# A two-layer metaformer block: constants in one array, two groups loaded first, and the steps of the pipeline placed in half slots

**Profiler page.** One profiled execution on the slowest core, in us unless ns is written; L12 is line 12 of the kernel. 1 busy time (PEld: TensorE's weight loads), 2 busy tenths in 40 slices (PEclk: granted clock), 3 DMA queues, 4 the chain that ended last, 5 costly groups with the idle time before them and its releaser, 6 DMA issues.

```text
span 736.2 us, 9889 instructions
## 1 busy us (share of the span) xinstructions
PE 562.1 (76%) x3650; PEld 268.4 (36%) x3650; DVE 432.7 (59%) x842; ACT 389.1 (53%) x466; POOL 253.8 (34%) x216
## 2 busy tenths in 40 slices
PE   2644864864697878797887778797788788898996
PEld 1242342334333423353333434352344433333442
DVE  3255546476655665666856766756755756575622
ACT  2214422721484656564773557564774467477662
POOL 2021432153133343426343442516242423452324
PEclk9999955975598978999999979898999999999998
DMA  4601400502160117002340118002430117022050
GB/s 66 102 1 43 89 0 3 130 1 59 36 153 1 31 29 175 14 1 74 89 99 2 31 45 186 1 3 72 99 75 1 32 47 169 1 77 55 1 131 28
DMA packets 29374, 41.47 MB, mean 56 GB/s; under 512 B 13328, under 2 KB 20624, under 8 KB 29328
## 3 DMA queue, kind: packets, MB, share of 16 engines
q1 hardware_dynamic: 28688, 38.75, 23.0%
q0 software_dynamic: 640, 2.10, 0.9%
HBM read 38.22 MB, written 2.62 MB: 55 GB/s over the span
## 4 chain that ended last, share of the span: by engine, by line
PE 53%; DVE 25%; ACT 8%; issue 7%; POOL 6%; DMA 0%; SPq 0%; POOLq 0%; DVEq 0%; ACTq 0%
PE hP L865 16%; PE yP L881 14%; PE sA L791 3%; PE sA L777 3%; DVE nacc L1166 3%; PE sA L804 3%; PE sA L798 3%; ACT H L708 2%; PE sC L894 2%; POOL stat_b L512 2%; DVE xcen_b L993 2%; PE sA L753 2%; DVE YW L1210 2%; DVE xnrm L993 2%; PE sA L788 2%
## 5 line engine op out<-in xcount | busy, mean ns | idle before, releaser
L708 ACT ACTIVATE H<-hP,b 128x1024 f32<-128x1024 f32 x192 | 211.3, 1114 | 118.6 <-PE hP L865 117.8
L865 PE MATMUL hP<-xT,w 128*64 128x512 f16 x1536 | 217.5, 410 | 1.6 <-ACT H L708 1.6
L881 PE MATMUL yP<-H,w 128*64 128x512 f32 x768 | 206.5, 620 | 5.1 <-DVE YW L1210 5.0
L570 POOL TENSOR_TENSOR ACC<-ACC,YW 128x512 f32<-128x512 f32 x96 | 132.5, 1387 | 180.2 <-DVE YW L1210 180.1
L865 PEld LDWEIGHTS hP<-xT,w 128*64 128x64 f16 x1536 | 83.7, 116 | 126.9 <-issue 75.3
L1210 DVE SCALAR_TENSOR_TENSOR YW<-yP,b,WB 128x512 f32<-128x512 f32 x96 | 71.2, 744 | 51.1 <-PE yP L881 51.1
L881 PEld LDWEIGHTS yP<-H,w 128*64 128x64 f32 x768 | 54.3, 143 | 47.2 <-issue 16.0
L1166 DVE SCALAR_TENSOR_TENSOR nacc<-PAD,taps,nacc 128x528 f32<-128x528 f32 x56 | 53.6, 958 | 1.5
L535 POOL TENSOR_TENSOR stat_n<-stat_n,neg_half 128x8 f32<-128x8 f32 x8 | 13.2, 1648 | 105.1 <-DVE stat_n L1110 105.1
L723 PE MATMUL sA<-ident,xsplit_b 128*128 128x128 f16 x64 | 8.1, 306 | 53.5 <-DVE xsplit_b L1000 53.5
L777 PE MATMUL sA<-Vs,proj 128*32 128x128 f32 x128 | 20.5, 399 | 35.0 <-DVE Vs L1094 35.0
(11 more groups left out here) (144 smaller groups left out, 741.7 us busy)
## 6 DMA issues: line engine op xcount, KB each, us to landing
WB<-w_scratch SPq DMA_DIRECT2D x128, 256.0 KB, 5.2
X<-in_x SPq DMA_DIRECT2D x8, 256.0 KB, 8.4
out<-X POOLq DMA_DIRECT2D x8, 256.0 KB, 2.8
H<-in_L_ffn_W SPq DMA_DIRECT2D x2, 512.0 KB, 6.8
H<-in_L_ffn_W SPq DMA_DIRECT2D x2, 256.0 KB, 4.2
w<-in_L_ffn_W SPq DMA_DIRECT2D x1, 512.0 KB, 5.3
w_scratch<-wTs SPq DMA_DIRECT2D x16, 32.0 KB, 1.8
w<-in_L_ffn_W SPq DMA_DIRECT2D x1, 256.0 KB, 4.5
```

The lines of the kernel that those rows point to most:

```text
L570: pool.tensor_tensor(ACC[ACC_OF[m]][:, cols], ACC[ACC_OF[m]][:, cols], YW[:, u % 4, :], ALU.add).then_inc(summed, 1)
L708: nc.scalar.activation(H[:, s % RING, :], hP[s % 2][:, :], ACT.Gelu, bias=b1[l][:, e * ch + c:e * ch + c + 1], scale=1.0 / WS)\
L865: mm = nc.tensor.matmul(hP[s % 2][b * C:(b + 1) * C, hf * HALF:(hf + 1) * HALF], w1[l][:, sp, w, b * C:(b + 1) * C], xT[l][g % 2][:, hf * ...
L881: mm = nc.tensor.matmul(yP[hf][a * C:(a + 1) * C, :], w2[l][:, (2 * j + a) * ch + c, :], H[:, (2 * ch * j + 2 * c + a) % RING, hf * HALF:( ...
```

**Timings so far.**

| | before |
|---|---|
| median of 3 runs | 736.46 us |
| the profiled execution, its own time | 737.98 us |
| its span in the profile | 736.2 us |
| PE busy (matmul) | 562.1 us, 76% |
| DVE busy | 432.7 us, 59% |
| ACT busy | 389.1 us, 53% |
| POOL busy | 253.8 us, 34% |
| hidden products, L865, with 1536 instructions | 217.5 us |
| output products, L881, with 768 instructions | 206.5 us |
| Gelu, L708, with 192 instructions | 211.3 us |
| ACT table loads, 28 at L592 and 28 at L708 | 35.9 us each |
| first and last Gelu start | 64.3 us, 724.2 us |

**Computes.**

```python
x = x + _L0_conv_ref(_ln_c(x), ...)        # state-space mixer
t = _to_tokens(x)
t = t + _L0_ffn_ref(_ln_t(t), ...)         # experts, hidden 128
x = _from_tokens(t, x)
x = x + _L1_conv_ref(_ln_c(x), ...)        # 3x3 divisive normalisation
t = _to_tokens(x)
t = t + _L1_ffn_ref(_ln_t(t), ...)         # experts, hidden 256

# _L0_conv_ref, per image of L = 256 tokens
xbcdt = u @ W_in
dt = softplus(xbcdt[..., 160:] + dt_bias)
KV = einsum('bls,blhp->bhsp', B_ssm, V * (dt * -exp(A_log))[..., None])
y = einsum('bls,bhsp->blhp', C_ssm, KV) + V * D_param
y = (y - mean(y)) / sqrt(var(y) + 1e-05) * ln_gamma + ln_beta
out = y @ W_out

# _L1_conv_ref
norm_pool = 1 / sqrt(Pk + Ps + (beta + 1e-6))   # Pk: 8x8 mixing of x*x, Ps: 3x3 neighbours of x*x
out = x * norm_pool * gamma_outside + beta_outside

# both expert stages: 8 experts, the two largest gates weigh the outputs, every expert is computed
for e in range(8):
    h = gelu(xf @ W1[e] + b1[e], approximate=False)
    out = out + w_dense[:, e:e + 1] * (h @ W2[e] + b2[e])
```

**Modification.** The 25 small and large parameter arrays are laid out on the host as one array of constants (`consts`, 128 rows, in a first part and a rest) and four weight arrays, and are loaded by six transfers in place of about fifty. The tokens of group 1 are loaded right behind the first constants. The float weights of the experts' first layer land in the tile that later holds the spread gate weights, in place of the ring of hidden activations. The splitting of the weights of layer 0 is moved ahead of the mixer, that of layer 1 behind the gate weights of group 0. All steps have new places, now in half slots; the output product of a chunk (`second`) stands at the half slot behind the hidden product. `ab` of the first two groups and `cd` of the last one are shifted by half a slot. The order of the users of `sA` and `sC` is now taken from the walk itself.

```diff
 PE_AT = dict(
-    ab=dict(turn_a=13, proj0=17, proj1=19, proj2=20, c_cols=21, state=23, y0=24, y1=26, y_sums=28,
-            mix_out=29, turn_b=32, gate=35, send=36),
-    cd=dict(turn_c=5, pool0=6, turn_u=13, turn_d=20, gate=22, send=25),
-    final=(13, 16, 24, 26))
+    ab=dict(turn_a=15, proj0=16, proj1=16.5, proj2=17, c_cols=18, state=25.5, y0=27, y1=27.5, y_sums=29,
+            mix_out=29.5, turn_b=35, gate=35.5, send=38.5),
+    cd=dict(turn_c=6, pool0=8, turn_u=15, turn_d=23, gate=23.5, send=27.5),
+    final=(13.5, 15, 21, 22))
 ACT_AT = dict(
-    ab=dict(sums_a=5, turn_a=13, proj0=17, proj1=18, proj2=19, c_cols=21, decay=21, y0=24, y1=26,
-            sums_b=30, turn_b=31, top2=35, send=36),
-    cd=dict(sums_c=1, turn_c=5, norms=11, sums_d=16, turn_d=20, top2=23, send=25),
+    ab=dict(sums_a=0.5, turn_a=14, proj0=15, proj1=16, proj2=17, c_cols=19, decay=23, y0=26, y1=27, sums_b=30,
+            turn_b=34.5, top2=35.5, send=37.5),
+    cd=dict(sums_c=0.5, turn_c=6, norms=13, sums_d=17, turn_d=22, top2=25, send=26.5),
     final=NO_FINAL)
 DVE_AT = dict(
-    ab=dict(centre_a=0, sums_a=7, norm_a=10, decay=21, values=22, state=23, y_sums=28, mix_out=29,
-            centre_b=29, sums_b=30, norm_b=31, top2=35, weights=35),
-    cd=dict(centre_c=0, sums_c=1, norm_c=3, pool0=7, pool1=8, pool2=9, pool3=10, turn_u=14, centre_d=15,
-            sums_d=16, norm_d=18, top2=23, weights=24),
-    final=(13, 16, 24, 26))
+    ab=dict(centre_a=-7, sums_a=2, norm_a=11, decay=17.5, values=23, state=24.5, y_sums=28.5, mix_out=30.5,
+            centre_b=30.5, sums_b=32.5, norm_b=35, top2=36.5, weights=37.5),
+    cd=dict(centre_c=-2, sums_c=0.5, norm_c=5, pool0=9.5, pool1=10, pool2=10.5, pool3=11, turn_u=16, centre_d=16,
+            sums_d=18, norm_d=20.5, top2=24, weights=25),
+    final=(12.5, 13.5, 20.5, 22))
 POOL_AT = dict(
-    ab=dict(sums_a=7, norm_a=9, state=26, y_sums=28, sums_b=29),
-    cd=dict(sums_c=1, norm_c=2, scale=12, sums_d=16),
+    ab=dict(sums_a=2.5, norm_a=12.5, state=20.5, y_sums=27, sums_b=34),
+    cd=dict(sums_c=2, norm_c=13, scale=13.5, sums_d=19.5),
     final=NO_FINAL)
 SP_AT = dict(
-    ab=dict(decay=22, send=35),
-    cd=dict(send=26, piece1=30, piece2=34, piece3=38),
+    ab=dict(decay=-1, send=35),
+    cd=dict(send=33.5, piece1=43, piece2=33.5, piece3=54.5),
     final=NO_FINAL)
-STORE_AT = 36
+STORE_AT = 30.5
 AB_LEAD = 36
...
+AB_SHIFT = (-0.5, -0.5, 0, 0, 0, 0, 0, 0)
+CD_SHIFT = (0, 0, 0, 0, 0, 0, 0, -0.5)
+CD_LEAD = 4.5
+
+
 def ab_start(g):
-    return moe_start(0, g) - AB_LEAD
+    return moe_start(0, g) - AB_LEAD + AB_SHIFT[g]
 
 
 def cd_start(g):
-    return moe_start(0, g) + E * CHUNKS[0] + LAG + 4
+    return moe_start(0, g) + E * CHUNKS[0] + LAG + CD_LEAD + CD_SHIFT[g]
 
...
-def walk(moe, final, ab, cd, at, store=None):
-
-    for slot in range(ab_start(0), moe_start(1, GROUPS - 1) + 2 * SLOTS):
+def walk(moe, final, ab, cd, at, store=None, second=None):
+
+    for half_slot in range(2 * (moe_start(0, 0) - 3 * SLOTS), 2 * (moe_start(1, GROUPS - 1) + 3 * SLOTS)):
+        slot = half_slot / 2
         for g in range(GROUPS):
             for layer in range(2):
                 s = slot - moe_start(layer, g)
                 if 0 <= s < E * CHUNKS[layer] + LAG + 2:
-                    moe((layer, g), s)
+                    if s == int(s):
+                        moe((layer, g), int(s))
+                    elif second:
+                        second((layer, g), int(s))
...
                     if slot == final_slots(layer, g, at)[half]:
                         final((layer, g), half)
+        for g in range(GROUPS):
             if store and slot == moe_start(1, g) + STORE_AT:
                 store(g)
...
-LOADS = {"in": 4, "out": 4, "experts0": 9, "conv1": 7, "experts1": 7}
-PREP = {"in": 3, "out": 10, "bias": 11, "experts0": 15, "experts1": 20}
-
-
-def build_metaformer(nc, x, W_in, dt_bias, A_log, D_param, ln_gamma, ln_beta, W_out, g0_w, g0_b, m0_W1, m0_b1,
-                     m0_W2, m0_b2, gamma_k, gamma_s, beta, beta_out, gamma_out, g1_w, g1_b, m1_W1, m1_b1, m1_W2,
-                     m1_b2, out):
+LOADS = {"first": 1, "rest": 1, "w1_0": 1, "w2_0": 1, "w1_1": 1, "w2_1": 1}
+
+
+FIRST = dict(win_f=PROJ, dtb=HEADS, alog=HEADS, dpar=HEADS, wout_f=C, gam_col=1, bet_col=1)
+REST = dict(gw_f0=E, gb0=E, b1_0=E * CHUNKS[0], b2_0=PAIRS, gw_f1=E, gb1=E, b1_1=E * CHUNKS[1], b2_1=PAIRS, taps=9,
+            nbias=1, go_col=1, bo_rep=C, mix=P)
+PREP = {"in": 3, "experts0": 7, "out": 14, "bias": 15, "experts1": 20}
...
-        w1_f = H[:, 0:2, :].rearrange("p n h -> p (n h)")
-        w1_f1 = H[:, 2:4, :].rearrange("p n h -> p (n h)")
+        w1_f = [WB[1][:, 2, :], WB[1][:, 0:2, :].rearrange("p n h -> p (n h)")]
...
             sp.dma_start(tiled(X0[0]), grouped(xd, 0)).then_inc(x_loaded[0], 16)
-            load("in", both_halves(win_f, W_in) + [(dtb[:, :], rep(dt_bias)), (alog[:, :], rep(A_log))])
...
-            sp.wait_ge(zeroed, 2)
-            gk = gamma_k.rearrange("a b i o -> (a b i) o")
-            for half in range(2):
-                for grp in range(8):
-                    r = half * C + grp * 8
-                    sp.dma_start(mix[r:r + 8, r:r + 8], gk[:, grp * 8:grp * 8 + 8]).then_inc(mix_loaded, 16)
...
+            sp.dma_start(K[:, 0:n_first], consts[:, 0:n_first]).then_inc(loaded["first"], 16)
+            sp.dma_start(tiled(X0[1]), grouped(xd, 1)).then_inc(x_loaded[1], 16)
+            sp.dma_start(w1_f[0], m0_W1).then_inc(loaded["w1_0"], 16)
+            sp.dma_start(K[:, n_first:], consts[:, n_first:]).then_inc(loaded["rest"], 16)
+            sp.dma_start(w2[0][:, :, :].rearrange("p n f -> p (n f)"), m0_W2).then_inc(loaded["w2_0"], 16)
+            sp.dma_start(w1_f[1], m1_W1).then_inc(loaded["w1_1"], 16)
+            sp.dma_start(w2[1][:, :, :].rearrange("p n f -> p (n f)"), m1_W2).then_inc(loaded["w2_1"], 16)
 
             def spread_weights(l, g):
 
                 i = g % 2
                 sp.wait_ge(wts[l].sem, wts[l].at(g))
                 sp.dma_start(scratch[l][i].rearrange("e (t p) -> (e t) p", p=P), wTs[l][:, :]).then_inc(w_out[l][i], 16)
-                sp.wait_ge(w_out[l][i], 16 * (g // 2 + 1))
 
             def spread_piece(l, g, j):
 
+                sp.wait_ge(w_out[l][g % 2], 16 * (g // 2 + 1))
                 if g >= 1:
                     sp.wait_ge(scaled, 8 * POS[(l, g - 1)] + 2 * j + 2)
+                elif l == 1:
+                    sp.wait_ge(prep, PREP["experts1"])
                 for a in range(2):
                     sp.dma_start(WB[l][a * C:a * C + C, j, :],
                                  scratch[l][g % 2][2 * j + a:2 * j + a + 1, :].partition_broadcast(C)
                                  .rearrange("c a n -> c (a n)")).then_inc(w_in[l][j], 16)
 
             def ab(g, k):
-                if k == "decay" and g + 1 < GROUPS:
-                    if g >= 1:
-                        sp.wait_ge(x0b.sem, x0b.at(g - 1))
-                        sp.wait_ge(ln_v["a"].sem, ln_v["a"].at(g - 1, 2))
+                if k == "decay" and 1 <= g < GROUPS - 1:
+                    sp.wait_ge(x0b.sem, x0b.at(g - 1))
+                    sp.wait_ge(ln_v["a"].sem, ln_v["a"].at(g - 1, 2))
                     sp.dma_start(tiled(X0[(g + 1) % 2]), grouped(xd, g + 1)).then_inc(x_loaded[(g + 1) % 2], 16)
...
                     act.wait_ge(h_ready, n + 1)
                     if n == 0:
-                        act.wait_ge(prep, PREP["experts1"])
-                        act.wait_ge(loaded["experts0"], 16 * LOADS["experts0"])
-                    elif m == (1, 0) and s == 0:
-                        act.wait_ge(loaded["experts1"], 16 * LOADS["experts1"])
+                        act.wait_ge(loaded["rest"], 16)
...
                     if s == 0:
+                        if g == 0:
+                            pe.wait_ge(prep, PREP[f"experts{l}"])
                         pe.wait_ge(trS["bd"[l]].sem, trS["bd"[l]].at(g))
                     if n >= 2:
...
+            def second(m, s):
+                l, g = m
+                ch = CHUNKS[l]
                 unit = y_unit(m, s)
                 if unit:
                     j, hf, c = unit
                     u = 8 * POS[m] + 2 * j + hf
                     if g == 0 and j == 0 and hf == 0 and c == 0:
-                        pe.wait_ge(loaded[f"experts{l}"], 16 * LOADS[f"experts{l}"])
+                        pe.wait_ge(loaded[f"w2_{l}"], 16)
                     pe.wait_ge(gelu_done, CHUNK_BASE[m] + 2 * ch * j + 2 * c + 2)
...
-            walk(moe, final, ab, cd, PE_AT)
+            walk(moe, final, ab, cd, PE_AT, second=second)
...
                     normalise("a", g, [])
                     if g == 0:
                         prepare("in")
+                        prepare("experts0")
...
-                    if g == 0:
-                        prepare("experts0")
...
                 elif k == "top2":
-                    if g == 0:
```

(106 more changed lines are left out.)

11 lines of the change are left out of this document (1 added, 10 removed).

**Outcome.** The edit saved 16.2% of the run time.

The changed kernel takes 617.86 us (616.19 to 618.31), the kernel before beside it 736.96 us. The ratio is 0.838 (95% interval 0.8361 to 0.8398), so 119 us are gone, about twice what was forecast.

A forecast was written before the change was run, and what follows sets the result against it. PE was taken to set the pace in the steady part, losing time to waits for side steps. 736.5 - 52 (PE's waits) - 8 (start) = 676.5 us; predicted 677 us, range 650 to 708 us.

The forecast's parts named there:

- waits of PE: PE between 100 and 640 us: four waits for side steps total 108.8 us; half, about 52 us, taken as gone.
- the start: Before the first experts: layer 1 weight split (4.8 us) and group 1's a norm leave the chain, with fewer loads; about 8 us.
- That PE sets the pace and lacks only the inputs of side steps: Steady part, 300 to 400 us: PE busy 80.5 of 100 us, held by side steps too close behind their inputs.
- The change parts each from its input: PE's b norm transposes 5.5 slots behind, state product 2.5, gate transpose three, turn_u 1.5; each covers most of a 2-6 us wait.
- the discount of one half: The rest of the 108.8 us stays or returns as waits for Gelu, the final transposes or DVE.
- The clock: PE's clock: if it falls less in denser work, more is gained; no size given.
- The rival to the slower side: Now adjacent b norm and final transposes hold PE some 8 us per group beyond removed waits: 745 us; chance of slower 0.06.

**Why the prediction was wrong.**

The direction was right, the time was not: 677 us with a range of 650 to 708 us, against 617.86 us. The forecast took 52 us off for waits of PE and 8 us for the start. Measured over the whole kernel, PE's idle time fell by 95.3 us and its busy time by 24.4 us.

**The main cause of the outcome** is the new placing of the steps on all engines together, with the output products at half slots of their own. With it alone, and the old loads, the kernel took 639.39 us, 0.8653 of before, and four steady groups (from the fourth group's mixer output to the eighth's) took 259.5 us, exactly as with the whole change, instead of 328.6 us. With the packed loads and the moved weight splits alone it took 733.61 us, and those groups 327.8 us.

**That PE sets the pace and lacks only the inputs of side steps** was half right. PE was the busiest engine, and over the four groups, with 1826 PE instructions in either trace, its idle time fell from 58.5 to 5.8 us. That it idled because side steps stood too close behind their inputs did not hold, as the next step shows.

**The step that failed** is "The change parts each from its input" with "half of the 108.8 us, about 52 us, as gone": that the distance between a step of PE and its input was the mechanism, and half of four waits of PE its worth: those for the normalised b norm before its transposes, for the mixer's values before the state product, for the gate weights before their transpose, and for GpSimd's scaling before turn_u, 108.8 us together between 100 and 640 us of the kernel before. Four things speak against it.

- The tables don't part all four. The row of the b norm names VectorE's normalising: it stood one slot ahead of PE's transposes (31 and 32) and now stands in the same one (35 and 35). The row of the gates names the weights: one slot ahead (35 and 36), and still one (37.5 and 38.5). The prediction counted from the mixer's output product and from the gate product, further back in the chain. Only the state product (from 1 slot to 2.5) and turn_u (from 1 to 1.5) are parted from what their rows name. Yet from 100 us on the four waits fell from 108.8 us to 7.8 us together, that of the b norm from 45.2 to 6.6 us and that of the gates from 21.2 us to nothing. (Half of 108.8 us is 54.4 us, not 52; that changes nothing.)
- With these four gaps widened in the kernel before, and only the evacuations behind them moved along, the kernel took 737.25 us, 0.9965 of before. The four waits vanished from its trace, but between 200 and 600 us 40.2 us of PE waiting for VectorE before the experts' output products and 21.1 us of waiting for Gelu took their place. 11.1 us of this result were lost at the start, where the first group now waited for the second one's tokens; in the four steady groups, which that doesn't touch, PE's idle time fell only from 58.5 to 49.9 us. With some VectorE blocks taken apart on top, the wait moved again: 740.31 us, and 50.95 us idle.
- From the other side, with steps of the b norm on VectorE and GpSimd drawn together, and no step of PE moved, the changed kernel took 640.09 us, though PE's transposes then stood 4 slots behind their input instead of none. With the a and c norms, the gates and the 3x3 filter moved nearer to the b norm, and one step of PE moved by a slot, it took 644.87 us.
- With the output products back right behind the hidden products it took 637.98 us, and with that and all places rounded to whole slots 714.75 us. Of these last 97 us, 28 came back when ScalarE's two copies of the mixer's `y` stood in the slots of their products instead of a slot ahead, and VectorE's state step one slot earlier.

As these runs have it, a wait that is read from one engine's list isn't a term to be taken off: it is where a loop through PE, ScalarE, VectorE and GpSimd shows. The change moved all its parts. So the discount of one half, for waits that come back elsewhere, was wrong in both cases. They came back nearly in full when only PE's four steps and their evacuations moved, and hardly at all when all steps moved: from 200 us to the end of the changed kernel PE's largest wait is that for Gelu, 5.3 us in all.

**The clock** was named as a possible extra and put at nothing. PE's busy time is a term: the same 1826 instructions kept PE busy for 270.1 us at a granted clock of 0.91 and 253.75 us at 0.99, 16.3 us in four groups; over the whole kernel busy time fell by 24.4 us. The granted clock of a stretch lies between 0.50 (1.2 GHz) and 1.00 (2.4 GHz). In the kernel before it was 0.50 from 100 to 120 us, where PE was busy for 8.5 of 20 us; in the changed kernel it was 1.00 in all but one of the 21 stretches of 20 us from 180 to 600 us, with PE busy for 18.49 us or more in each. But there it was also 0.51 from 80 to 100 us, with PE busy for 17.58 us. Less idle time and a higher clock go together only roughly over the runs (0.91 with 58.5 us idle and 0.99 with 5.8, but also 0.91 with 38.3 and 0.95 with 50.95), and so do clock and busy time (at 0.91 it was 270.1 us before and 277.2 us with all places rounded). No run changed the clock by itself: that the placing raised it by taking the long idle stretches out, and that all of the 16.3 us is the clock's, is argued, not shown.

**The start** was put at 8 us, by fewer loads and by the split of the layer 1 weights and the norm of the second group leaving the chain. The first Gelu starts at 58.20 us instead of 64.35, 6.15 us; the packed loads and moved weight splits alone brought it to 59.50 us and the kernel 0.8%, about 6 us. That was nearly right, but as a separate term it was mis-stated. With the new order the packed loads are worth about 20 us, since VectorE centres the second group before the first one's decay. With the old loads it sat idle there for 24.82 us until those tokens came.

**The rival to the slower side**, the b norm and its transposes in one slot and the final transposes right behind the last sum holding PE, did not come about: between 200 and 616 us the first wait 2.0 us in five groups, the second 1.7 us in two. Its 745 us don't follow from its price either: 8 us more than the removed waits give back, in each of eight groups, would have been 736.5 - 8 + 64 = 792.5 us.

What stays open: which single places of the new tables carry how much. Each undoing cost 20 to 97 us, they overlap, and neither of the two subsets tried brought the gain to the kernel before.

**What to carry to other kernels.**

When each engine works strictly in its given order and steps of a side pipeline stand between those of a main one, a wait in the busiest engine's list says where the loop shows, not what removing it gives; expect it to move unless all engines of the loop are placed anew. Measure a step's distance from the instruction that the row names, not from one further back. Compare schedules by the length, PE idle and PE busy of the same groups with the same instruction counts, and count PE's busy time as a term of its own, since it changes with the order. In an experiment that moves steps, look at the first group apart: 11 us of the widened gaps' result came from there. Check each step for standing ahead of what it waits for, but by the wait in the trace: a copy a slot ahead of its product cost ScalarE up to 3.0 us at a time in the changed kernel and up to 8.9 us with all places rounded.

**What the runs showed of the hardware.**

A VectorE instruction with two inputs in SBUF took 1.74 us beside GpSimd work here and 0.68 us otherwise. The kernel before, timeline of both engines:

```profile
339.19 1.26 POOL L549 TENSOR_TENSOR X2b<-X,bo_rep 128x512 f32<-128x512 f32 x1
339.26 1.74 DVE L993 TENSOR_TENSOR xcen_b<-xcen_b,stat_b 128x512 f32<-128x512 f32 x1 [1.53 <-POOL stat_b L512]
```

The normalising takes 1.74 us and ends 0.55 us after GpSimd's addition. In the changed kernel the same instruction starts ahead of GpSimd's:

```profile
356.31 0.68 DVE L967 TENSOR_TENSOR xcen_b<-xcen_b,stat_b 128x512 f32<-128x512 f32 x1
356.47 1.65 POOL L544 TENSOR_TENSOR ACC<-ACC,YW 128x512 f32<-128x512 f32 x1 [0.42 <-DVE YW L1183]
357.03 1.38 DVE L970 CAST xsplit_b<-xcen_b 128x512 f16<-128x512 f32 x1
```

It takes 0.68 us, and GpSimd's addition takes 1.65 us against a median of 1.27 us for that line. In the five groups from 200 us on the normalising took 1.74 us in the median before and 0.68 us after. A cast, which has one input, shows the same beside GpSimd: 1.38 us here, 0.43 us at 359.77 us. Over the four groups, VectorE's 402 instructions took 210.4 us before and 195.9 us after. With the new places alone they took 196.9 us and with the loads and weight splits alone 209.6 us, so it is the new places that took some 14 us of work off VectorE. The Trainium skill, "SBUF — State Buffer", section "SBUF: two separate sides", says that the port pair shared by the two engines is "an exclusive lock, not a bandwidth split": a VectorE instruction with two inputs in SBUF and a GpSimd instruction that reads SBUF hold it for a whole instruction, whichever starts first. This trace agrees: 1.74 us is about the 1.19 us to the end of GpSimd's instruction and most of the instruction's own 0.68 us.
